# A two-layer graph network on one core: the opening matmuls, the weight loads, the first index copies and the residual of layer 1 are placed anew

## The edit

Six things change together. After the constants are made, TensorE runs 24 extra matmuls on the identity before it waits for the scaled weights. The node weights of layer 0 are loaded by two engines: the two scalar ones by SyncE, without a wait, the six vector ones by ScalarE. The load of `z1` moves from ScalarE in the main phase to SyncE in the node phase, behind the first two batches. The load of `X1` moves from one DMA on ScalarE to 69 DMAs on SyncE, one tile of 91 nodes a quad, and VectorE waits for each. The index copies of the first four groups move to the end of VectorE's node phase, with a semaphore of their own. The two fills of the rows of `acc[1]` behind the last node go from ScalarE to SyncE, and only into the branch for general edges.

```diff
+WARM = 24
...
+        z1 = sb("z1", [TR, NTILE])
...
-        def load_node_weights(eng, n, w_in):
-
-            a0, b0, a1, b1, _, _ = node_and_output_weights(n)
+        def load_scalar_weights(eng, n, w_in):
+
+            a0, b0 = node_and_output_weights(n)[0:2]
             eng.dma_start(ra[n][:, 0:S0], a0).then_inc(w_in, 16)
             eng.dma_start(ra[n][:, S0:2 * S0], b0).then_inc(w_in, 16)
+
+        def load_vector_weights(eng, n, w_in):
+
+            a1, b1 = node_and_output_weights(n)[2:4]
             for c in range(3):
...
                 def sync_setup(sp):
-                    sp.wait_ge(zeroed, 1)
-                    load_node_weights(sp, 0, w_in[0])
+                    load_scalar_weights(sp, 0, w_in[0])
+
+                def scalar_setup(act):
+                    act.wait_ge(zeroed, 1)
+                    load_vector_weights(act, 0, w_in[0])
...
                 def tensor_setup(pe):
                     pe.wait_ge(consts, 7)
+                    keep_clock(WARM)
                     pe.wait_ge(zeroed, 8)
...
                     dve.wait_ge(chk, 2)
+                    dve.wait_ge(big_in, 80)
+                    for j in range(QUAD):
+                        dve.tensor_copy(idx[:, j, :], src_sb[:, j * CHUNKS:(j + 1) * CHUNKS]).then_inc(first_idx, 1)
                     dve.tensor_scalar(flag[:, :], worst1[:, :], 0.0, None, ALU.is_le)
...
-                    rolled(sp, NBATCH // 2, batches, tail=2)
+                    batches(0)
+                    sp.wait_ge(zf_out, 16)
+                    sp.dma_start(z1[:, :], z_flat[0:NTILE * TR].rearrange("(t p) -> p t", p=TR)).then_inc(z1_in, 16)
+                    with sp.Fori(1, NBATCH // 2) as i:
+                        batches(i)
...
+                    beside["scalar"](act)
                     std(0)
...
+                            def load_x1(t):
+
+                                wait_for(sp, x1_in, 16 * t)
+                                sp.dma_start(x1_tile(t), xs[tile_rows(t), :]).then_inc(x1_in, 16)
...
                                     store_split(i + 2)
+                                if n == 0 and within(i + 2 - LAG, 0, NTILE):
+                                    load_x1(i + 2 - LAG)
...
-                            sp.wait_ge(sums_zero1, ZERO1)
+                            sp.wait_ge(sums_zero1, 16 * NTILE)
...
-                                waits_alone(pool, e.idx_done, g + 1, 1)
+                                if n == 0 and isinstance(g, int) and g < QUAD:
+                                    pool.wait_ge(first_idx, g + 1)
+                                else:
+                                    waits_alone(pool, e.idx_done, g + 1 - (QUAD if n == 0 else 0), 1)
...
-                        act.dma_start(z1[:, :], z_flat[0:TAIL0].rearrange("(t p) -> p t", p=TR)).then_inc(z1_in, 16)
-                        act.dma_start(X1[:, :].rearrange("p (t f) -> p t f", f=F), xs[0:TAIL0, :].rearrange("(t p) f -> p t f", p=TR)).then_inc(x1_in, 16)
-                        for h in range(2):
-                            rest = (ROWS - TAIL0) // 3
-                            act.dma_start(acc[1][h, TAIL0:ROWS, :].rearrange("(p k) f -> p k f", k=3),
-                                          zero[0:rest, :].unsqueeze(1).broadcast_to([rest, 3, F])).then_inc(sums_zero1, 16)
...
                                 if n == 0:
+                                    if h == 0:
+                                        dve.wait_ge(x1_in, 16 * (t + 1))
...
-                        dve.wait_ge(z1_in, 16)
                         with dve.If(is_windowed(dve)):
-                            layers[0][0]()
                             layers[0][1]()
-                            dve.wait_ge(x1_in, 16)
                             layers[0][2]()
```

More of the change, by code:

```diff
@@ L216, in gnn_kernel @@
         zf_out = sem("zf_out")
+        z1_in = sem("z1_in")
+        first_idx = sem("first_idx")
         def keep_clock(count):
@@ L342, in sync_next @@
                     sp.wait_ge(zeroed, 7)
-                    load_node_weights(sp, 1, w_in[1])
+                    load_scalar_weights(sp, 1, w_in[1])
+                    load_vector_weights(sp, 1, w_in[1])
                     load_output_weights(sp, 1, u_in[1])
@@ L470, in first_phase @@
                                "vector_early": radial_weight_parts, "vector_late": vector_late,
-                               "sync": sync_setup, "sync_next": sync_next, "sync_end": sync_end, "gpsimd_end": gpsimd_end})
+                               "scalar": scalar_setup, "sync": sync_setup, "sync_next": sync_next, "sync_end": sync_end, "gpsimd_end": gpsimd_end})
         def node_phase(X, beside):
@@ L540, in _ @@
                     sp.wait_ge(xs_out, 16 * NBATCH)
-                    sp.wait_ge(zf_out, 16)
+                    sp.wait_ge(z1_in, 16)
                     beside["sync_end"](sp)
@@ L748, in main_phase @@
             split_mid, split_lo, split_out = sem("split_mid"), sem("split_lo"), sem("split_out")
-            x1_in, z1_in, sums_zero1 = sem("x1_in"), sem("z1_in"), sem("sums_zero1")
+            x1_in, sums_zero1 = sem("x1_in"), sem("sums_zero1")
             n_stats, n_moments, n_newton, n_shift = sem("n_stats"), sem("n_moments"), sem("n_newton"), sem("n_shift")
@@ L839, in main_phase @@
                 X1 = tmp("X1", [TR, NTILE * F])
-                z1 = tmp("z1", [TR, NTILE])
                 accin = tmp("accin", [TR, 2, 2, F])
@@ L948, in drain @@
                                 last = NTILE - 1
+                                if n == 0:
+                                    load_x1(last)
                                 windows_stored(last - 2)
@@ L975, in tile @@
                             def tile(t):
+                                if n == 0:
+                                    load_x1(t)
                                 load_sums(t)
@@ L988, in _, with zero_rest @@
                         layers = [layer(L0), layer(L1)]
+                        def zero_rest():
+                            for h in range(2):
+                                rest = (ROWS - TAIL0) // 3
+                                sp.dma_start(acc[1][h, TAIL0:ROWS, :].rearrange("(p k) f -> p k f", k=3),
+                                             zero[0:rest, :].unsqueeze(1).broadcast_to([rest, 3, F])).then_inc(sums_zero1, 16)
                         with sp.If(is_windowed(sp)):
@@ L998, in _ @@
                         with sp.Else():
+                            zero_rest()
                             layers[0][3]()
@@ L1025, in windowed @@
                             def windowed():
-                                rolled(pool, NQUAD, quad)
+                                rolled(pool, NQUAD, quad, head=2)
                             def chunk(m):
```

## The program it belongs to

```python
h = jnp.maximum(_layernorm(x, axis=-1), 0.0)
x = x + _L0_gnn_ref(h, node_vec1, src, dst, edge_attr_4, edge_attr_12, ...)
h = jnp.maximum(_layernorm(x, axis=-1), 0.0)
x = x + _L1_gnn_ref(h, src, dst, edge_attr_64, edge_attr_4, ...)
...
# inside a layer, for node features h and edges src -> dst:
e = project(h)[edge_src]                     # gather of 160 features an edge
w = silu(edge_features @ W_fc1) @ W_fc2      # layer 0;  layer 1: edge_query @ tp_weight
m = products(w, e, edge_attr)
agg = jax.ops.segment_sum(m, edge_dst, num_segments=N)
return skip(h) + output(agg)                 # layer 0: both scaled by z = node_vec1
```

## Where the time went without the edit

| what | value |
|---|---|
| time, median of 3 runs | 2408.53 us (2405.12 to 2410.95) |
| the profiled execution: its own time, its span | 2391.7 us, 2390.1 us |
| PE busy | 2080.9 us, 87% |
| DVE busy | 1522.1 us, 64% |
| ACT busy | 1263.0 us, 53% |
| POOL busy | 1659.0 us, 69% |
| mean granted TensorE clock | 0.971 of full speed |
| PE 80%, issue 10%, all else under 2% each | shares of the chain that ended last |

### Its profile

How to read it: one execution, slowest core, us unless ns; L and a number is a source line. 1 busy time by engine, 2 the same in 40 slices (tenths; PEclk the granted TensorE clock), 3 DMA queues, 4 the chain that set the end, 5 groups by cost and what they waited for, 6 DMA issues and landing times.

```text
span 2390.1 us, 76057 instructions
## 1 busy us (share of the span) xinstructions
PE 2080.9 (87%) x20252; PEld 1492.0 (62%) x20252; DVE 1522.1 (64%) x5133; ACT 1263.0 (53%) x6585; POOL 1659.0 (69%) x1719
## 2 busy tenths in 40 slices
PE   6956888888888888888886999999999999999997
PEld 5745666666666666666664666666666666666665
DVE  4324776677777777777674666666666666666664
ACT  3414455555555555555552555555555555555554
POOL 3124777777777777777772777777777777777773
PEclk9988999999999999999996999999999999999998
DMA  7463444444444444444442344444444444444442
GB/s 175 160 155 87 116 121 124 113 121 124 123 124 124 124 120 121 122 121 121 117 120 60 97 109 104 106 103 106 108 108 107 108 107 105 104 104 106 108 106 71
DMA packets 268830, 272.26 MB, mean 114 GB/s; under 512 B 88529, under 2 KB 230986, under 8 KB 268656
## 3 DMA queue, kind: packets, MB, share of 16 engines
q0 software_dynamic: 82976, 147.77, 25.4%
q1 hardware_dynamic: 159268, 111.55, 16.5%
q10 hardware_dynamic: 26539, 12.40, 2.0%
HBM read 219.47 MB, written 52.05 MB: 114 GB/s over the span
## 4 chain that ended last, share of the span: by engine, by line
PE 80%; issue 10%; ACTq 1%; DMA 1%; ACT 0%; DVE 0%; SPq 0%; POOL 0%; POOLq 0%; DVEq 0%
PE aps L804 28%; PE wps L784 15%; PE wps L782 11%; PE tps L824 8%; PE tps L1094 6%; PE hps L777 3%; PE tps L825 2%; PE tps L1096 2%; PE aps L1120 1%; PE tps L1098 1%; ACTq L1374 1%; PE aps L1119 1%; DMA split_d<-rad_p 0%; PE aps L1110 0%; DMA accin<-acc 0%
## 5 line engine op out<-in xcount | busy, mean ns | idle before, releaser
L1017 POOL DMA_INDIRECT G<-table,idx x1662 | 1622.0, 976 | 594.2 <-issue 457.0
L804 PE MATMUL aps<-Pr,S 128*32 128x160 f32 (+1 forms) x13296 | 712.3, 337 | 133.1 <-issue 125.5
L804 PEld LDWEIGHTS aps<-Pr,S 128*32 128x32 f32 x13296 | 445.5, 110 | 319.1 <-issue 256.7
L791 DVE TENSOR_TENSOR Pr<-wps,G 128x288 f32<-128x288 f32 x1385 | 550.1, 446 | 0.0
L793 DVE TENSOR_TENSOR Pr<-wps,G 128x384 f32<-128x384 f32 x554 | 306.2, 553 | 374.0 <-PE wps L784 237.4
L784 PE MATMUL wps<-tp_sb,query 64*128 64x224 f32 x1662 | 391.3, 369 | 0.0
L1233 ACT ACTIVATE agg_sb<-aps 128x64 f32<-128x64 f32 x554 | 121.9, 220 | 430.9 <-PE aps L804 427.1
L1401 DVE TENSOR_TENSOR S<-eq,meta_sb 128x384 f32<-128x384 f32 x554 | 307.4, 555 | 41.9 <-PE aps L804 31.8
L784 PEld LDWEIGHTS wps<-tp_sb,query 64*128 64x128 f32 x1662 | 291.5, 188 | 62.4 <-issue 46.2
L809 ACT ACTIVATE agg_sb<-aps 32x32 f32<-32x32 f32 x1662 | 312.9, 188 | 19.4
L782 PE MATMUL wps<-fc_sb,hid 100*128 100x192 f32 x1662 | 319.6, 328 | 0.0
(11 more groups left out here) (138 smaller groups left out, 1790.8 us busy)
## 6 DMA issues: line engine op xcount, KB each, us to landing
query<-query_t SPq DMA_DIRECT2D x139, 192.0 KB
G<-table,idx POOLq DMA_INDIRECT x1662
rad<-split_d SPq DMA_DIRECT2D x417, 54.0 KB
accin<-acc SPq DMA_DIRECT2D x138, 113.8 KB
acc<-sums SPq DMA_DIRECT2D x554, 20.0 KB
acc<-zero POOLq DMA_DIRECT2D x20, 400.0 KB, 3.6
acc<-zero ACTq DMA_DIRECT2D x69, 113.8 KB
split_d<-rad_p SPq DMA_DIRECT2D x70, 108.0 KB
```

What stands on the lines that cost most here:

```text
L791: return dve.tensor_tensor(out_p[:, :, col:col + 3 * V1].rearrange("p c (d v) -> p c d v", d=3), w[:, :, w_col:w_col + V1].unsqueeze(2).br ...
L804: return nc.tensor.matmul(out_ap, s_ap, p_ap[:, cols], start=start, stop=stop, tile_position=tile)
L1017: pool.indirect_dma_start(out=G[:, j, c, :], out_offset=None, in_=table[n][:, :], in_offset=bass.IndirectOffsetOnAxis(ap=idx[:, j, c:c + 1 ...
```

## Timing with the edit

New time over old: 1.0372, so slower.

The changed kernel takes 2498.40 us (median of 4 runs, 2492.73 to 2501.67) against 2409.74 us, a ratio of 1.0372 with an interval of 1.0343 to 1.0401: 3.7% slower.

What follows compares the result with a forecast made beforehand. The prediction took layer 0 to run at the rate of the gathers, 1.27 us each, unchanged. 28 us at the main-phase opening plus 4 us at the node phase gave 32 us less, 2376 us, range 2363 to 2391.

Steps and rivals of the forecast that it cites:

- The opening of the main phase: Gap between node phase and first edge quad: TensorE's first radial matmul moves from 196.94 to near 168.5, saving 28 us.
- the 14.9 allowed: Main-phase opening, from first radial load's issue to TensorE's first radial matmul: about 3.5 us to land, plus 11.41 us.
- The 3.5 us for the load to land: Main-phase opening: estimated time from SyncE's issue of the first radial load at 153.60 to its landing near 157.
- the gathers start 6 us earlier: First quad's twelve gathers: they start some 6 us earlier and do not hold TensorE's earlier start.
- That nothing in the change alters the rate of layer 0: Layer 0 runs at the gathers' rate, 1.27 us each, which the change makes neither slower nor faster.
- the 28 us: Time saved at the opening before the first edge quad, claimed to reach the kernel's end whole.
- One residual load a quad costs under 1 us in all: SyncE's queue: the small z load and one residual load a quad should together cost under 1 us.
- The rival with slower quads: Extra issue and waits on SyncE and VectorE stretch 69 layer-0 quads by 0.6 us, 41 us, to 2418; slower given 0.03.
- The node phase 4 us shorter: Node phase start: two queues bring the scaled weights at 10 or 11 instead of 14.65, saving 4 us.
- The burst of 24 matmuls: Node phase start: the extra matmuls fall into TensorE's wait for the scaled weights.

## Looking back

### Why the prediction was wrong

Forecast were 2376 us, 32 us less than before; measured were 2498.40 us, 88.7 us more by the medians. The main cause: the tile load of the residual `X1` was put into SyncE's in-order queue in front of the load of the sums that the same quad needs. The sums came 0.8 us later, and TensorE's wait for them, which had been 1.2 to 1.6 us in nearly every quad of layer 0, became 1.8 to 2.1 us. Behind most of these longer waits TensorE ran at its lower clock; the quad then took up to 21 us, the sums were in time, the wait was 0.2 us, the clock recovered, and it began again. Over the middle of the layer the granted clock was 0.84 instead of 0.99, and layer 0 went from 1062.6 to 1204.8 us. With this load alone moved some lines up, behind the radial loads, the clock was 0.99 again, layer 0 1081.9 us, and the kernel took 2375.76 us.

Point by point:

- The opening of the main phase: forecast was that TensorE's first radial matmul moves from 196.94 to 168.5 us once ScalarE no longer issues the residual load and the zero fills. It came at 167.22. The cause was right; with only the residual in tiles on SyncE and the two fills gone in the kernel before, the first radial weights came at 172.1 instead of 198.5 us. That the number is so close is luck: the first radial load was issued 5.2 us later than assumed (158.82 instead of 153.60), and the way from there to the first matmul was 8.4 us instead of the 14.9 allowed. The 3.5 us for the load to land, a term of that sum, stood on no row of the kernel before; the split began 1.9 us behind the issue. Nor did the gathers start 6 us earlier: the first ran at 159.56 instead of 160.35, and TensorE had no wait for them there.
- That nothing in the change alters the rate of layer 0, so that the 28 us reach the end whole: this is the step that failed. It took the rate of GpSimd's gathers (1.27 us each) as the limit and left aside that TensorE kept up with them only at its upper clock. At the changed kernel's clock 273 gathers instead of 315 were done in 400 us, and layer 0 lost 142.2 us.
- One residual load a quad costs under 1 us in all: failed with it. Its issue is small, 0.37 us more between the stores and the load of the sums (7.50 against 7.13 us), but it lies ahead of the longest wait that TensorE has in a quad. Added alone to the kernel before, as a load into a tile that nobody reads, it made the time 2558.45 us and the clock 0.78.
- The rival with slower quads (0.6 us each, 2418 us) named the right place and nearly the right size for a quad at the upper clock (16.02 instead of 15.21 us), but not the clock. The quads grew by 142.2 / 69 = 2.1 us on average. Most of this is the clock: with eight useless matmuls in the wait the sums were as late, the clock stayed at 1.00 and layer 0 took 1095.6 us, 109.2 us less.
- The node phase 4 us shorter: the scaled weights came at 11.16 instead of 14.65 us, near the forecast, and it started 3.4 us earlier; but it ended 5.6 us later (last row store at 153.39 instead of 147.80). TensorE waited 13.07 us instead of 2.9 for a row buffer whose store sat in SyncE's queue behind 6400 elements of 4 bytes, as it had before: it came to the buffer 4.7 us sooner, and the store landed 5.4 us later, which stays open. With that store of `z` put behind the first four stores, the wait was gone and the last row store was issued at 140.12 us.
- The burst of 24 matmuls: without it the kernel took 2505.51 us. It neither caused the loss nor brought a gain that these runs can tell from their spread.

The Trainium skill (TensorE: Matmul & The Clock Gate, section "HAM oscillation — how this bites in real kernels") tells of a matmul loop that waits for a DMA in every round and loses its clock in every round. The trace agrees in kind, though not in every round: the longer wait and the loss of clock came in about every second quad, and the granted clock was 0.84 over 400 us. The Trainium skill (DMA: Bandwidth & Descriptors, section "Queues, rings and completion order") says that a DMA engine takes the descriptors of one ring in order; the trace agrees, as the row store issued behind the store of `z` was awaited until 60.31 us, and the wait was gone when the order was turned.

### What to carry to other kernels

Before adding a DMA to a queue, look at what stands behind it in the same round and who waits for that last; a small load belongs where the issuing engine waits anyway. A stage that keeps pace only at TensorE's upper clock has no slack to give: read the granted clock and the recurring wait together, quad by quad and not by the sum of the waits, which fell here while the stage got slower. If the wait cannot be shortened, matmuls of no use in it can pay (against 2498.40 us, on different chips: 2375.76 by moving the load, 2393.51 by filling the wait, 2343.90 with both and the `z` store behind the first row stores).

### What the runs showed of the hardware

With a wait of 1.2 to 1.6 us in nearly every quad of 15 to 16 us the mean granted clock of a 400 us stretch was 0.99; with waits of 1.8 to 2.1 us in 13 of 23 quads it was 0.84, a mix of its levels of 2.4 and 1.2 GHz, and in the kernel before with one load added in that place, with ten waits of 2.0 to 2.5 us, it was 0.78. The 0.37 us that the load adds to SyncE's chain are 25.5 us over 69 quads; layer 0 lost 142.2 us, 5.6 times as much. The windows of the changed kernel show the clock at 0.50 (third figure from the end) soon after the burst of 24 matmuls:

```profile
15.00:20.00 5.00, 5.00 (x17) 3.79 (x17) 1.73 (x9) 1.76 (x7) 2.02 (x3) 0.50 1.08 339
```

TensorE was busy without a break from 15 to 20 us by the records, and yet at the lower level. The kernel before shows 1.00 in the same stretch, with 17 matmul records in 4.72 us: its matmuls were no faster, so the granted clock of 1.00 there is not to be relied on, and the step between two transposes (0.21 us from 15.28 to 15.49 us, against 0.11 us right behind the burst in the changed kernel, 12.06 to 12.17 us) tells the level better.
